# One vision tower on one core: order of scaling, up projection, table and norm around the last small softmax

## The diff under test

Four orders of calls are changed. VectorE: the two subtractions and scalings that make z1 come ahead of the lookup of the first table. ScalarE: the rows of slot tile 0 are scaled ahead of the four exponentials. TensorE: the first table is made in one piece, the three fillers between its parts and the four behind it are gone, the four behind the turn of z1 are five, and both halves of tile 0's up projection come ahead of the first turn of the probabilities.

```diff
             moments("1", last.f)
+            normed("1", z1, u, last.f)
             look_up("tableA", 0, EARLY)
-            normed("1", z1, u, last.f)
...
+            rows_in(0)
             for r in range(STRIPS):
                 exps("f", of_strip(r), last, strip_ring[r], f"fs{r}", D2 ** -0.5)
-            rows_in(0)
             mid_half(0, 0)
...
             keep_busy(22, bank)
-            table("tableA", 1, EARLY_TILES, EARLY, range(0, 7))
-            keep_busy(3, bank)
-            table("tableA", 1, EARLY_TILES, EARLY, range(7, EARLY_TILES))
-            keep_busy(4, bank)
+            table("tableA", 1, EARLY_TILES, EARLY, range(0, EARLY_TILES))
             turn_rows(last, "hnT", z1, norm["1"]["out"], last.f)
-            keep_busy(4, bank)
+            keep_busy(5, bank)
             fqk(last)
             for j in range(2):
                 fvalues(last, j)
             fscores(last)
             turn_in(0)
-            up_half(0, 0)
+            up(0)
             turn_probs(last, "f", 0, last.f)
-            up_half(0, 1)
             turn_in(1)
```

## The program it belongs to

```python
h = tokens(x, W)                                   # 2048 tokens x 256
h = h + attention(layernorm(h), W_qkv, W_out)      # 16 heads of 64
u = layernorm(h)
hn = layernorm(u) * ln1_g + ln1_b
q, k, v = hn @ wq + bq, hn @ wk + bk, hn @ wv + bv # 16 heads of 16
x2 = u + softmax(q @ k.T / 4) @ v @ wo + bo
hn2 = layernorm(x2) * ln2_g + ln2_b
idx = argmax(hn2 @ gate_w + gate_b)                # one of 8 experts for each token
moe = relu(hn2 @ w1[idx] + b1[idx]) @ w2[idx] + b2[idx]
out = h + x2 + moe
```

## Baseline

| | |
|---|---|
| median of 3 runs | 705.43 us (705.25 to 705.53) |
| profiled execution's own time | 703.14 us |
| span of that execution | 701.4 us |
| TensorE busy | 662.7 us (94%) |
| VectorE busy | 346.3 us (49%) |
| ScalarE busy | 248.2 us (35%) |
| GpSimd busy | 197.5 us (28%) |
| mean granted TensorE clock | 0.985 |
| TensorE's share of the chain that ended last | 88% |

### One profiled run, no edit

The page is one execution under the profiler, slowest core; times in us unless marked ns, Lnnn a source line. Parts: engine busy times, 40 slices in busy tenths (PEclk is TensorE's granted clock), DMA queues, the critical chain, the costliest instruction groups (busy, mean ns, idle before and its releaser), DMA issues.

```text
span 701.4 us, 16636 instructions
## 1 busy us (share of the span) xinstructions
PE 662.7 (94%) x6639; PEld 549.7 (78%) x6639; DVE 346.3 (49%) x829; ACT 248.2 (35%) x555; POOL 197.5 (28%) x266
## 2 busy tenths in 40 slices
PE   5898999999999999999999999988599999999994
PEld 5776786886886887788688688678489998999994
DVE  1325458459548746845845953876336302222221
ACT  0215146226326325424622732440343332323220
POOL 2252105114313312410511431321333152433321
PEclk9999999999999999999999999999879999999998
DMA  9980130140031022023014000005991999999500
GB/s 205 327 196 4 46 91 3 45 120 0 30 107 27 30 71 63 9 66 90 0 39 125 0 30 1 1 33 202 378 351 59 374 384 326 326 343 331 181 6 0
DMA packets 46585, 88.04 MB, mean 126 GB/s; under 512 B 2815, under 2 KB 34336, under 8 KB 44561
## 3 DMA queue, kind: packets, MB, share of 16 engines
q1 hardware_dynamic: 41984, 76.55, 34.2%
q0 software_dynamic: 3632, 9.37, 4.0%
q10 hardware_dynamic: 928, 1.57, 0.8%
HBM read 74.11 MB, written 13.50 MB: 125 GB/s over the span
## 4 chain that ended last, share of the span: by engine, by line
PE 88%; DMA 4%; DVE 3%; ACT 1%; issue 1%; POOL 1%; ACTq 0%; SPq 0%; DVEq 0%; POOLq 0%
PE proj L1309 36%; PE score L1673 11%; PE proj L1490 8%; PE proj L1374 8%; PE score L1324 6%; PE turn L1428 4%; PE mix L1469 3%; PE score L1397 2%; PE mix L1451 2%; PE score L1414 2%; DMA qkv_raw<-in_L_attn_W_qkv 2%; PE turn L1335 1%; DMA features<-patches 1%; PE score L1636 1%; PE mix L1309 1%
## 5 line engine op out<-in xcount | busy, mean ns | idle before, releaser
L1309 PE MATMUL proj<-zT,qk_w 128*128 128x256 f32 x512 | 117.0, 382 | 2.8 <-POOL qk_w L562 2.2
L1309 PEld LDWEIGHTS proj<-zT,qk_w 128*128 128x128 f32 x512 | 94.9, 190 | 17.8 <-POOL qk_w L562 2.4
L1309 PE MATMUL proj<-slot_inT,stream_w 128*128 128x128 f32 x736 | 89.2, 280 | 8.9 <-ACT slot_inT L1256 8.9
L1309 PEld LDWEIGHTS proj<-slot_inT,stream_w 128*128 128x128 f32 x736 | 87.9, 196 | 10.6 <-ACT slot_inT L1256 9.4
L1673 PE MATMUL score<-stream_w,midT 128*128 128x256 f32 x368 | 83.6, 380 | 0.0
L1673 PEld LDWEIGHTS score<-stream_w,midT 128*128 128x128 f32 x368 | 68.1, 190 | 8.3
L525 POOL TENSOR_TENSOR fprobs<-fprobs,rsum_f 128x512 f32<-128x512 f32 x32 | 32.8, 1044 | 140.4 <-DVE rsum_f L687 140.4
L1273 ACT ACTIVATE midT<-proj,b_now 128x128 f32<-128x128 f32 x112 | 32.1, 369 | 95.1 <-PE proj L1309 95.1
L1490 PE MATMUL proj<-out_w_sb,oT 128*128 128x256 f32 x256 | 59.4, 384 | 1.9 <-ACT oT L1084 1.1
L1374 PE MATMUL proj<-v_w,zT 128*64 128x512 f32 x256 | 58.5, 599 | 0.0
L1490 PEld LDWEIGHTS proj<-out_w_sb,oT 128*128 128x128 f32 x256 | 47.2, 190 | 10.8 <-ACT oT L1084 3.2
(11 more groups left out here) (196 smaller groups left out, 1068.9 us busy)
## 6 DMA issues: line engine op xcount, KB each, us to landing
stream_w<-in_L_ffn_w SPq DMA_DIRECT2D x46, 1024.0 KB, 9.8
image_rows<-in_x SPq DMA_DIRECT2D x7, 768.0 KB, 5.2
patches<-patch_rows SPq DMA_DIRECT2D x7, 768.0 KB, 4.3
features<-patches SPq DMA_DIRECT2D x14, 384.0 KB, 5.2
kept_rows<-kept SPq DMA_DIRECT2D x8, 512.0 KB, 2.9
qkv_raw<-in_L_attn_W_qkv SPq DMA_DIRECT2D x2, 1536.0 KB, 9.6
out_w_sb<-in_L_attn_W_out SPq DMA_DIRECT2D x1, 1024.0 KB, 13.7
b_rows<-in_L_ffn_b SPq DMA_DIRECT2D x1, 1024.0 KB, 17.1
```

Source lines behind the costliest of these rows:

```text
L1309: ins = pe.matmul(out_ap, lhsT, rhs, start=(n == 0), stop=(n == len(pairs) - 1))
```

## Timing with the edit

Change in run time: -0.58%.

The changed kernel takes 701.11 us (median of 5 runs, 699.45 to 702.65) against 705.43 us (703.66 to 705.53, 5 runs) of the kernel before: 4.3 us less, ratio 0.9942, 95% interval 0.9921 to 0.9964. The forecast was 701.7 us in a range of 699.8 to 704.0.

What follows compares the result with a forecast made beforehand. Near 480 to 526 us TensorE was taken to be held by two waits, on a softmax and a routing step. Front 1.4 + middle 3.8 - low clock 1.4 = 3.8 us of 705.43: predicted 701.7 us, range 699.8 to 704.0.

Steps and rivals of the forecast that it cites:

- The path behind the change: Behind the two waits TensorE runs almost without a gap and the chain follows it to the end; gains should last.
- The softmax is not delayed: Middle: with the slot_inT eviction (0.79 us) first, the softmax ends no earlier for it; last scaling at 510.1, before 511.49.
- The middle, 3.8 us at full clock: Whole up projection inside the 8.02 us wait; last scaling to mix 2.4 us instead of 6.2, a gain of 3.8.
- The return: Mix and second transpose, run at half clock after the long idle, give back about 1.4 us.
- A low clock behind the wait for the probabilities: After TensorE idles about 4.6 us in the middle, the clock falls to 0.50 again, costing about 1.4 us.
- The front, 1.4 us by an earlier projection: Table to projection: five fillers cost about 2.1 us, next projection starts at 491.7 instead of 493.14; gain 1.4 us.
- The strongest way to the other side: Shorter filler keeps the clock at 0.50 through projections and scores behind hnT; 7 us come back, about 708; slower: 0.05.

Runs made afterwards that it cites:

- the repeat: The whole change run once more with no edit, against the kernel before: 699.69 us (12 runs) against 703.64 us, ratio 0.9947.

## Afterwards

### Why the prediction was right, and which of its steps missed

**The main cause.** In what follows the front is the change to table, fillers and norms, the middle the change to tile 0's rows and up projection, and the last scaling that of the probabilities on GpSimd, which the mix waits for. The changed kernel is 4.3 us faster (4.0 us when measured again, ratio 0.9947) because work of TensorE that stood behind a wait now runs inside it, and filler that stood ahead of the turn is gone from the path. The plainer part is the second half of tile 0's up projection. With both halves in the wait for the probabilities, the first mix begins 2.79 to 2.86 us after the last scaling, in three traces; with the second half behind the turn it began 5.16 to 6.19 us after it, in three traces. The 5.16 us had the turn nearly at full clock (1.19 us) and the 2.79 to 2.86 us had it at half (1.90 to 1.97), so the order and not the clock makes this difference. Scaling the rows early makes the room, but gains nothing by itself: alone it left the time as it was (704.31 against 703.84 us, ratio 0.9998, 0.9985 to 1.0011). Scaling and whole up projection together, with the old front, took 1.3 us off (ratio 0.9982, 0.9969 to 0.9995), and the new front alone also took 1.3 us off (0.9979, 0.9963 to 0.9996).

**The path behind the change keeps what is gained.** The prediction said so, and the traces agree: from the first down projection to the end it is 174.97 us before, 174.96 us after, and 174.96 to 174.99 us in all eight traces, with spans given to 0.1 us.

**The softmax is not delayed by the rows that go ahead of it, nor hurried.** Right: from the end of the turn of tile 0's gathered rows to the last scaling it is 9.55 or 9.56 us in all eight traces.

**The middle, 3.8 us at full clock less 1.4 us for the low clock.** The mechanism was right and the sizes near. From the last scaling to the first down projection the traces with the old order (before, and the front alone) have 14.94 and 13.91 us, those with the new order and no filler 13.39, 12.27 and 11.90 us: 1.9 us less in the mean, where the forecast's two terms make 2.4. The forecast had the first mix 2.4 us after the last scaling (1.7 us for the turn and 0.7 for the copies) and it was 2.86, with the turn at 1.97 us and the mix just behind the last copy. The return was 1.8 us in the profiled execution (mix to down, 10.53 against 8.75 us) and 0.7 and 0.4 us in two others.

**A low clock behind the wait for the probabilities, priced at 1.4 us.** It came. The granted clock was 1.00 until 512 us, then 0.61 and 0.50 as TensorE came back from 4.88 us of idling. With eighteen fillers in that wait of the changed kernel it stayed at 1.00, turn and mix took 1.09 and 1.12 us in place of 1.97 and 1.96, and the kernel took 697.66 us (4 runs, ratio 0.9904, 0.9882 to 0.9926). The Trainium skill, in "TensorE: Matmul & The Clock Gate", section "What's actually happening", says that a monitor sets the array's clock by how busy the engine has been of late, to half or to full rate and nothing between. The traces of this wait agree with that: the stretches with fillers show 1.00, those after the idle wait 0.50, and 0.61 is a stretch of two microseconds in which it changed. Another spell does not fit it: with the old front and the same fillers the clock fell to 0.55 in 506 to 508 us, with TensorE busy for 2.00 of 2.00 us, and there the measurement decides.

**The front, 1.4 us by an earlier projection.** This is the step that failed in its reason, though not much in its size. The forecast let the table run at full clock and end at 488.5 us, and the projection start at 491.7. In the profiled execution the clock fell half a microsecond into the table instead of near its end; the table took 5.71 us where its halves had taken 1.73 and 1.85, and the projection began at 493.23 us, 8.59 us after the table's start, against 8.06 before. With the new front alone the projection began 7.87 us after the table's start, and most of what that trace gained lay elsewhere. What the traces show the front to buy is a smaller loss to that low clock. Before, 14 filler records stood ahead of the turn. At half clock they cost 1.63 + 2.05 us, and the two records more behind the turn give back about 0.5 (an estimate from the 2.34 us that ten took). So in two traces of the old front in which the low clock began within the table's first microsecond, the stretch from the table to the turn of tile 0's rows took 19.83 and 19.71 us; under the new front it took 18.35 twice. (The fillers gone are worth more than that, but the low clock lasted as long as before, so that TensorE reached the projections within it and they took 1.0 to 1.2 us longer.) Where the low clock came late or ended early it was 16.86 and 16.94 us against 16.69 twice. The mean gain over these eight is 0.8 us, not 1.4. The norms' new place keeps the turn off the lookup's heels: in the changed kernel the lookup could only begin at 490.39 us, with the turn running since 490.21, and norms behind it would have come later than that. That part was not run by itself.

**The strongest way to the other side.** The low clock reaching into the projections behind hnT did happen, in the profiled execution and in the repeat: the first two groups of four records took 1.91 and 1.25 us, and 1.91 and 1.53 in the repeat, against 1.13 and 1.03. It cost 1.0 and 1.3 us, not the 7 us named, because the clock came back within the second group, before the scores.

**What stays open.** The number came out nearer than its steps deserve: the traces give 1.9 us for the middle and 0.8 us for the front, 2.7 together, against a forecast of 3.8 and medians of 4.3 and 4.0. The rest is not located, and that the forecast lies near it is in part luck. The two parts alone make 1.3 + 1.3 us, the whole 4.3 and 4.0. The ratios of the parts multiply to 0.9961, and the whole's interval of 0.9927 to 0.9967 holds that, so a plain sum is possible; it is also possible that the parts help each other through the clock: with eighteen fillers in the wait for the probabilities, the old front gave 701.75 us and the new one 697.66 us (the kernel before beside them 703.64 and 703.84), 4.1 to 4.3 us of difference, of which one pair of traces shows 3.0 between the table and the turn; but that pair is the slowest of the old front's twelve runs and the fastest of the new front's four. Also, the traces differ by a spell of low clock far ahead of the change, between 60 and 66 us or between 34 and 40 us: the five traces that have it reach the table at 484.6 to 485.3 us, the three without at 482.8 to 483.1 us. That is 2 us of scatter from a stretch in which all the kernels have the same code. Both first profiles have that spell; they differ by only 0.5 us because the one of before had its low clock late in the front (16.86 us from table to turn), and the changed one had it early (18.35 us), and behind the wait until 519 us, over mix and second turn (10.53 us from mix to down, against 8.75).

### What to carry to other kernels

When an in-order engine waits for a chain on other engines, look for work whose inputs are there, and move all of it into the wait; moving half of it, with the rest left between the end of the wait and the next long chain, gained nothing here. Filler that guards the clock belongs where the engine would idle and not where it runs anyway: 36 filler records in a 4.88 us wait took about 2 us more off beside the new front and 0.6 us, not clear of noise, beside the old one, while 14 on the path took 3.7 us at half clock. Where a clock gate makes a kernel's time scatter by 2 us, cut several traces at the same marks and compare the stretches, as one pair of profiles can hide the whole gain.

### What the runs showed that was not expected

The low clock can begin while TensorE is at work, and last while it is busy throughout. In all eight traces it fell after the gap of 1.8 us ahead of the table, between 0.3 and 3.6 us into the table's work, and came back 3.4 to 10.2 us later. In the changed kernel it was at 0.50 from about 485 until 495 us, with PE at 2.00 of 2.00 us in each stretch from 486 us on; with the same gap before, it fell only at about 488.7 us and was back at about 492. With the front as before, the middle changed and fillers in the wait, the clock fell during the up projection after no gap longer than 0.90 us; its windows:

```profile
504.00:506.00 2.00, 1.10 (x23) 0.80 (x20) 1.39 (x3) 0.94 (x3) 0.00 (x0) 1.00 1.08 359
506.00:508.00 2.00, 2.00 (x11) 2.00 (x12) 1.93 (x4) 1.29 (x3) 0.00 (x0) 0.55 1.09 382
508.00:510.00 2.00, 2.00 (x13) 2.00 (x12) 1.97 (x4) 0.54 (x1) 1.04 (x1) 0.60 1.01 384
510.00:512.00 2.00, 2.00 (x20) 2.00 (x19) 1.93 (x5) 0.52 (x2) 1.04 (x1) 1.00 1.08 351
```

The 32 records took 5.47 us there against 3.84. Most of that was hidden, as they ran in the wait; but with the fillers behind them the turn began 0.65 us after the last scaling, against 0.06 in the changed kernel with fillers. What decides when a spell begins and ends was not settled by these runs.
